# Node features in DRAM, a row ring of 30 batches, and two banks for the gates in a four-layer graph network

**Profile.** One profiled execution on the slowest core, in us unless ns is written; L12 is line 12 of the kernel. 1 busy time (PEld: TensorE's weight loads), 2 busy tenths in 40 slices (PEclk: granted clock), 3 DMA queues, 4 the chain that ended last, 5 costly groups with the idle time before them and its releaser, 6 DMA issues.

```text
span 17762.7 us, 239759 instructions
## 1 busy us (share of the span) xinstructions
PE 11686.9 (66%) x46175; PEld 9526.0 (54%) x46176; DVE 5716.4 (32%) x13026; ACT 1917.7 (11%) x5718; POOL 12382.8 (70%) x12861
## 2 busy tenths in 40 slices
PE   4666677766777667766676544655555555877799
PEld 3445455554555545554455433544444444866788
DVE  3222333333333233332333333222232234222255
ACT  0000110001000020001222133000000001000000
POOL 7777667776677757776577762777777775777565
PEclk5555555555555555555555555555555555555555
DMA  2111111112111111111111110111111112433322
GB/s 51 37 37 38 46 45 39 39 38 51 38 39 39 37 51 39 39 39 42 42 30 30 29 26 15 30 29 29 35 30 29 29 29 48 91 78 79 75 65 65
DMA packets 814027, 753.54 MB, mean 42 GB/s; under 512 B 452062, under 2 KB 502959, under 8 KB 813568
## 3 DMA queue, kind: packets, MB, share of 16 engines
q0 software_dynamic: 400544, 411.38, 13.2%
q1 hardware_dynamic: 280224, 175.70, 3.9%
q10 hardware_dynamic: 133056, 164.42, 2.6%
HBM read 524.87 MB, written 225.75 MB: 42 GB/s over the span
## 4 chain that ended last, share of the span: by engine, by line
POOL 46%; issue 21%; DMA 13%; PE 11%; DVE 3%; DVEq 2%; ACT 2%; SPq 1%; ACTq 0%; POOLq 0%
POOL RINGF L430 46%; DMA RINGF<-tab_gated,IDX 7%; PE ps L614 5%; DMA RINGF<-tab_gcn,IDX 4%; PE ps L686 2%; DMA RINGF<-tab_gin,IDX 2%; DVEq L967 2%; DMA RINGF<-tab_edge,IDX 1%; PE ps L733 1%; PE ps L742 1%; PE ps L699 1%; PE ps L610 1%; PE ps L684 1%; SPq L333 1%; ACT TEMP L522 0%
## 5 line engine op out<-in xcount | busy, mean ns | idle before, releaser
L430 POOL DMA_INDIRECT RINGF<-tab_gated,IDX x6252 | 5919.8, 947 | 2439.5 <-issue 1771.3
L614 PE MATMUL ps<-RINGF,OH 128*128 (+1 forms) x26560 | 5853.4, 415 | 1458.0 <-SPq L330 1457.8
L614 PEld LDWEIGHTS ps<-RINGF,OH 128*128 128x128 f32 x26560 | 5605.3, 323 | 2146.2 <-issue 2146.2
L430 POOL DMA_INDIRECT RINGF<-tab_gcn,IDX x3126 | 2960.1, 947 | 1335.5 <-issue 964.6
L956 DVE TENSOR_TENSOR A<-A,ps 128x640 f32 x1162 | 954.4, 821 | 6712.9 <-PE ps L614 6695.9
L931 DVE TENSOR_TENSOR OH<-ps,DLOC 128x1280 f32<-128x1280 f32 x1328 | 1969.5, 1483 | 0.3
L610 PE MATMUL ps<-ZERO 1*128 1x325 bf16 x2656 | 901.1, 438 | 1588.1 <-issue 1570.8
L430 POOL DMA_INDIRECT RINGF<-tab_edge,IDX x1563 | 1479.2, 946 | 611.9 <-issue 445.9
L430 POOL DMA_INDIRECT RINGF<-tab_gin,IDX x1563 | 1489.4, 953 | 504.2 <-issue 444.0
L699 PE MATMUL ps<-WT,TEMP 65*128 65x256 f32 x2112 | 1013.1, 631 | 350.4 <-ACT TEMP L500 350.4
L610 PEld LDWEIGHTS ps<-ZERO 1*128 1x128 bf16 x2656 | 172.1, 99 | 1942.2 <-issue 1917.9
(11 more groups left out here) (194 smaller groups left out, 8034.5 us busy)
## 6 DMA issues: line engine op xcount, KB each, us to landing
tab_gated<-TEMP ACTq DMA_DIRECT2D x528, 256.0 KB
RINGF<-tab_gated,IDX POOLq DMA_INDIRECT x6252
TEMP<-dloc_dram SPq DMA_DIRECT2D x166, 320.0 KB
kept<-OH SPq DMA_DIRECT2D x166, 320.0 KB, 3.0
RINGF<-kept SPq DMA_DIRECT2D x166, 320.0 KB, 2.9
RINGF<-tab_gcn,IDX POOLq DMA_INDIRECT x3126
RINGF<-tab_gin,IDX POOLq DMA_INDIRECT x1563
RINGF<-tab_edge,IDX POOLq DMA_INDIRECT x1563
```

The lines of the kernel that those rows point to most:

```text
L430: nc.gpsimd.indirect_dma_start(out=RINGF[:, at:at + D], out_offset=None, in_=table, in_offset=bass.IndirectOffsetOnAxis(ap=index[:, k:k + ...
L614: return nc.tensor.matmul(ps[:, base:][:, bass.ds(place, width)], onehots_, rows_, start=False, stop=False, skip_group_check=True)
```

**Timings so far.**

| | before |
|---|---|
| median of three runs | 17740.01 us |
| the profiled execution | 17764.47 us |
| its span | 17762.7 us |
| POOL busy | 12382.8 us (70%) |
| PE busy | 11686.9 us (66%) |
| DVE busy | 5716.4 us (32%) |
| ACT busy | 1917.7 us (11%) |

**Task.**

```
h = relu(layernorm(x)); x += relu(relu((h + sum_dst relu(h[src])) @ W1 + b1) @ W2 + b2)   # GIN
h = relu(layernorm(x)); x += gated(h)                                                     # 4 steps of a GRU
h = relu(layernorm(x)); x += gcn(relu(gcn(h)))                                            # two graph convolutions
h = relu(layernorm(x)); x += mean_dst leaky(batchnorm([h[dst], h[src] - h[dst]] @ W + b)) # over all edges
return x
```

**Modification.**

- X leaves SBUF. The start loads x into a part of RINGF (X0). In GIN and MIXED ACT fetches a chunk of x from DRAM into XIN at lag 0 (`fetch`), two positions before DVE adds it; in GIN and LAST ACT stores the new x (`store`) to x_gin and x_last. In MIXED the sum is copied to FEAT, where LAST reads it. The last stage loads x_last into a part of RINGF (X3), ahead of the kept rows, and adds the result there.
- RING is 30 in its place. Gather's waits and SP's loops follow from it.
- The gates have banks 5 and 6 in turn; ps_t and ps_t2 share bank 4. PE's gates for slot s wait for mix of slot s - 2; turn also waits for an earlier copied2, and turn2 for copied of its own position.
- XS, CEN and LN have two buffers. `scaled` is a stage of its own, at lag 3 in GIN and MIXED and 1 in LAST, and stands ahead of the stage with centre.
- The order of stages is new on PE, ACT and DVE; sigmoid and tanh are two stages on ACT.

The diff, cut to these:

```diff
-RING = 20
+RING = 30
...
-        ps_t, ps_t2 = bank(4)[:, 0:CH * P], bank(6)[:, 0:CH * P]
-        ps_gate = bank(5).rearrange("p (c f) -> p c f", c=CH)
+        ps_t, ps_t2 = bank(4)[:, 0:CH * P], bank(4)[:, CH * P:]
+        ps_gate = [bank(5 + k).rearrange("p (c f) -> p c f", c=CH) for k in range(2)]
...
+            for h in range(2):
+                sp.wait_ge(x_out[h], SLOTS * 16)
+            sp.dma_start(X3, x_last[:, 0:NB, :]).then_inc(x3_in, 16)
             groups_apart(sp, load_kept)
...
+            def fetch(table, turn):
+                def stage(s, odd, i, tail):
+                    c = act.value_load(CHUNK[:, bass.ds(s, 1)], min_val=0, max_val=NB + CH)
+                    if later(s, 2) or turn:
+                        act.wait_ge(s_xs, turn * SLOTS + s - 1)
+                    nc.scalar.dma_start(XIN[:, odd, :, :], chunk_of(table, c)).then_inc(x_come[odd], 16)
+                return stage
+
+            def store(table, turn):
+                def stage(s, odd, i, tail):
+                    c = act.value_load(CHUNK[:, bass.ds(s, 1)], min_val=0, max_val=NB + CH)
+                    act.wait_ge(s_xs, turn * SLOTS + s + 1)
+                    nc.scalar.dma_start(chunk_of(table, c), XS[:, odd, :, :]).then_inc(x_out[odd], 16)
                 return stage
...
-            positions(act, no_groups, (1, hidden), (4, typed(GIN)), (0, copied(GIN, D)), (2, root(0)),
-                      (3, copied2(GIN, ACT.Copy)), (4, send(GIN, tab_gated[1], TYPES * D, s_typed, GIN)))
+            positions(act, no_groups, (1, hidden), (0, copied(GIN, D)), (4, typed(GIN)),
+                      (4, send(GIN, tab_gated[1], TYPES * D, s_typed, GIN)), (3, copied2(GIN, ACT.Copy)), (2, root(0)),
+                      (2, store(x_gin, 0)), (0, fetch(x, 0)))
...
-                positions(act, no_groups, (1, gates(n)), (3, typed(n)), (0, copied(n, P)), (2, copied2(n, ACT.Copy)),
-                          (3, send(n, tab_gated[(n + 1) % 2], TYPES * D, s_typed, n)))
-            positions(act, no_groups, (1, gates(MIXED)), (0, copied(MIXED, P)), (2, root(1)),
-                      (3, copied2(MIXED, ACT.Copy)), (4, send(MIXED, tab_gcn[0], D, s_conv, 0)))
+                positions(act, no_groups, (1, gates(n)), (0, copied(n, P)), (1, bent(n)), (3, typed(n)),
+                          (3, send(n, tab_gated[(n + 1) % 2], TYPES * D, s_typed, n)), (2, copied2(n, ACT.Copy)))
+            for h in range(2):
+                act.wait_ge(x_out[h], SLOTS // 2 * 16)
+            positions(act, no_groups, (3, root(1)), (1, gates(MIXED)), (0, copied(MIXED, P)),
+                      (1, bent(MIXED)), (3, copied2(MIXED, ACT.Copy)), (0, fetch(x_gin, 1)),
+                      (4, send(MIXED, tab_gcn[0], D, s_conv, 0)))
...
-            positions(act, no_groups, (0, root(2)), (1, copied2(LAST, ACT.Copy)),
+            positions(act, no_groups, (1, copied2(LAST, ACT.Copy)), (0, root(2)), (0, store(x_last, 2)),
                       (2, send(LAST, tab_edge, D, s_conv, 2)))
...
+                    if later(s, lag + 1) or n:
+                        pe.wait_ge(s_copied2, n * SLOTS + (max(0, s - lag) if isinstance(s, int) else s - lag))
...
+                    if lag is not None:
+                        turns = min(s + lag + 1, SLOTS) if isinstance(s, int) else s + lag + 1
+                        pe.wait_ge(s_copied, n * SLOTS + turns)
...
-                    if n == MIXED and later(s):
-                        pe.wait_ge(s_ln, SLOTS * 3 + s * 3 - 2)
+                    if n == MIXED and later(s, 2):
+                        pe.wait_ge(s_xs, SLOTS + s - 1)
                     else:
-                        pe.wait_ge(s_feat, n * SLOTS + s)
+                        pe.wait_ge(s_feat, n * SLOTS if n == MIXED else n * SLOTS + s - 1)
...
-                positions(pe, products(n, D, SLOT, D), (3, make(n, ps_type, PITCH, WT[:, :], s_typed, n)),
-                          (1, gates(n)), (0, turn(n, P)), (2, turn2(n)))
+                positions(pe, products(n, D, SLOT, D), (1, gates(n)), (0, turn(n, P, 2)),
+                          (3, make(n, ps_type, PITCH, WT[:, :], s_typed, n)), (2, turn2(n, 2)))
...
-            positions(dve, sum_edges(MIXED), (0, pick(MIXED, False)), (2, mix_last), (1, pre(MIXED)),
-                      (2, scale_last(MIXED, 1)), (4, convolved(MIXED, 0, 4)))
+            positions(dve, sum_edges(MIXED), (0, pick(MIXED, False)), (3, scaled(MIXED, 1, False)), (2, mix_last),
+                      (1, pre(MIXED)), (4, convolved(MIXED, 0, 4)))
...
-            positions(dve, sum_edges(LAST), (0, last_in), (2, edge_out))
+            positions(dve, sum_edges(LAST), (1, scaled(LAST, 2, False)), (0, last_in), (2, edge_out))
```

More of the change, by code:

```diff
@@ L634, in products, with turn @@
                 return span
-            def turn(n, width):
+            def turn(n, width, lag):
                 def stage(s, odd, i, tail):
@@ L646, in turn, with turn2 @@
                 return stage
-            def turn2(n):
+            def turn2(n, lag=None):
                 def stage(s, odd, i, tail):
@@ L1001, in scaled @@
-            def scaled(n, turn, s, odd, feat):
-                dve.wait_ge(s_root, turn * SLOTS + s + 1)
-                V.reciprocal(LN[:, 3, :], LN[:, 2, :]).then_inc(s_ln, 1)
-                dve.wait_ge(s_ln, (turn * SLOTS + s) * 3 + 3)
-                by = LN[:, 3, :].unsqueeze(2).broadcast_to([P, CH, D])
-                if feat is not None:
-                    V.scalar_tensor_tensor(feat, CEN, 0.0, by, ALU.max, ALU.mult)
-                if later(s, 2) or n:
-                    dve.wait_ge(s_turned2, n * SLOTS + s - 1)
-                    dve.sem_inc(dve_go, 1)
-                V.scalar_tensor_tensor(NEXT[:, odd, :, :], CEN, 0.0, by, ALU.max, ALU.mult).then_inc(s_feat, 1)
@@ L1013, in after_mlp, with centre @@
-            def after_mlp(s, odd, i, tail):
-                c = chunk(s)
-                xs = chunk_of(X, c)
-                dve.wait_ge(s_hidden, s + 1)
-                V.scalar_tensor_tensor(XS[:, :, :], ps_x, 0.0, xs, ALU.max, ALU.add).then_inc(s_ln, 1)
-                centre(0, s, xs)
-                scaled(GIN, 0, s, odd, feat_of(c))
+            def centre(turn, s, odd):
+                at = turn * SLOTS + s
+                dve.wait_ge(s_xs, at + 1)
+                V.tensor_reduce(LN[:, odd, 0, :], XS[:, odd, :, :], AX_X, ALU.add).then_inc(s_sum, 1)
+                dve.wait_ge(s_sum, at + 1)
+                V.scalar_tensor_tensor(CEN[:, odd, :, :], LN[:, odd, 0, :].unsqueeze(2).broadcast_to([P, CH, D]),
+                                       -1.0 / D, XS[:, odd, :, :], ALU.mult, ALU.add).then_inc(s_cen, 1)
@@ new lines, in scaled, with stage @@
+            def scaled(n, turn, feat):
+                def stage(s, odd, i, tail):
+                    into = feat_of(chunk(s)) if feat else None
+                    dve.wait_ge(s_root, turn * SLOTS + s + 1)
+                    V.reciprocal(LN[:, odd, 3, :], LN[:, odd, 2, :]).then_inc(s_rstd, 1)
+                    dve.wait_ge(s_rstd, turn * SLOTS + s + 1)
+                    dve.sem_inc(dve_go, 1)
+                    by = LN[:, odd, 3, :].unsqueeze(2).broadcast_to([P, CH, D])
+                    if feat:
+                        V.scalar_tensor_tensor(into, CEN[:, odd, :, :], 0.0, by, ALU.max, ALU.mult)
+                    if later(s, 2) or n:
+                        dve.wait_ge(s_turned2, n * SLOTS + s - 1)
+                        dve.sem_inc(dve_go, 1)
+                    V.scalar_tensor_tensor(NEXT[:, odd, :, :], CEN[:, odd, :, :], 0.0, by, ALU.max, ALU.mult
+                                           ).then_inc(s_feat, 1)
+                return stage
@@ new lines, in after_mlp @@
+            def after_mlp(s, odd, i, tail):
+                dve.wait_ge(s_hidden, s + 1)
+                dve.sem_inc(dve_go, 1)
+                if later(s, 2):
+                    dve.wait_ge(x_out[odd], i * 16)
+                    dve.sem_inc(dve_go, 1)
+                dve.wait_ge(x_come[odd], i * 16 + 16)
+                V.scalar_tensor_tensor(XS[:, odd, :, :], ps_x[odd], 0.0, XIN[:, odd, :, :], ALU.max, ALU.add
+                                       ).then_inc(s_xs, 1)
+                centre(0, s, odd)
@@ L1110, in edge_out @@
                 V.tensor_copy(feat_of(c), ps_vu[:, :, D:P]).then_inc(s_conv, 1)
-            positions(dve, sum_edges(GIN), (0, pick(GIN, True)), (2, after_mlp))
+            positions(dve, sum_edges(GIN), (0, pick(GIN, True)), (3, scaled(GIN, 0, True)), (2, after_mlp))
             for n in GATED:
@@ L1233, in _ @@
             link(V.tensor_tensor(SUMS, SUMS, over_f(CNT), ALU.mult))
-            V.tensor_tensor(X[:, 0:NB, :], X[:, 0:NB, :], SUMS, ALU.add).then_inc(result, 1)
+            dve.wait_ge(x3_in, 16)
+            V.tensor_tensor(X3, X3, SUMS, ALU.add).then_inc(result, 1)
 def kernel(**inputs):
```

138 lines of the change are left out of this document (73 added, 65 removed).

**Outcome.** Faster: a run takes 4.1% less time than it did.

The changed kernel takes 17006.1 us (median of 4 runs, 17004.9 to 17007.2) against 17741.9 for the kernel before (4 runs, 17739.3 to 17744.3): a ratio of 0.9585, 95% interval 0.9569 to 0.9602. The forecast was 17045.2, range 16955 to 17200.

The account below looks back on a forecast made before the run. POOL, busy almost wholly with gathers, was taken as the bound. Stops of 441.3 and 222.5 us plus gaps of 38, less 7 at the end, made 694.8 us off 17740.0: 17045.2 us, range 16955 to 17200.

Parts of the forecast that it names:

- Stops: POOL's waits before gather 201: five vanish with a ring of 30, 441.3 us; the sixth, in CONV, gives 222.5 of 284.1.
- MIXED's tail: Positions after MIXED's last edge group: 9.5 us each instead of 11.6, with gates no longer waiting for mix.
- Rival (1): MIXED's tail gains nothing, as fetch joins the chain or root waits for its table: 17153 us, chance 0.18.
- Rival (2): MIXED's tail gains more, 8.2 us a position or less, so the sixth stop is gone: 16984 us, chance 0.12.
- Gaps: POOL's waits between passes for the next table: 38 us less together, between 0 and 60, from shorter tail positions.
- End: Last stage: loading X3 ahead of the first kept load costs 7 us, bounds 0 and 12.
- The catch-up: PE works off its lead while edges come: 18.6 us a position, 20.2 at no gain, against POOL's 25.0 for 20 rows.
- Rival (4): PE doesn't work off the lead in GATED and MIXED; slower than before beyond 22.9 us a position; chance 0.03.
- The marker: Sign named beforehand: SP still waiting for gathers late in each pass would show that PE caught up.
- Rival (5): Gathers get longer as DVE's tail work falls on them; 56 ns a gather loses all the gain; chance 0.02.

Follow-up runs that it names:

- order2: Changed kernel with ACT's send (one position later) and fetch in MIXED moved ahead of the copy of hidden rows and tanh: 16937.0 us, 0.9546 of the kernel before.
- x3late: Changed kernel with the load of X3 issued from ACT's queue after 20 groups of last-stage products, instead of from SP ahead of the kept loads: 16998.6 us.
- ringonly: Changed kernel with the old order of stages, single gate bank and old scale lag put back, keeping x in DRAM and the ring of 30: 17324.8 us.
- bankwait: Changed kernel with PE's gates waiting again for mix of the slot just before, both gate banks still in use: 18358.4 us, 1.0348 of the kernel before.
- copies run: Changed kernel with six more fp32 128x256 SBUF copies on VectorE in each position of the three GATED passes: 17062.2 us in its one execution.

**Why the prediction was right, and where it was not.**

**Stops.** As forecast: five gone, the sixth cut by 220.1 against 222.5. CONV's lead fell from 534.8 to 438.8, 96.0 against 97.

**MIXED's tail.** 9.36 us between two sends against 9.5, by the chain that was summed. Rival (1) is out, and the 2.8 us that the Trainium skill (ScalarE: Activation LUTs, What ACT_TABLE_LOAD costs) would add for two drains, an estimate from its figures, are not there: with two table loads a position, of 1.28 us each, root to root is 9.41 and all of it is accounted for without a drain. The wait of 2.32 us ahead of the tanh could have hidden one of the two, but the trace shows no idle time around either load. Rival (2), below 8.2 us a position, is not what this change does, but what order2 does: 6.96 us and 16937.

**Gaps: the term that was mis-sized.** 71.1 us against 38. GIN's tail position costs 5.27 us and not 6, GATED's 4.2 and not 5.4, LAST's 4.4 to 4.5 and not 5 to 5.6. Groups on ACT, of 2100 to 2300, 4080 to 4200 and 14080 to 14200:

```profile
L510 ACT ACTIVATE TEMP<-ps 64x256 f32<-64x256 f32 x38 | 14.3, 377 | 23.2 <-PE ps L697 20.8 <-ACT TEMP L570 2.4
...
L532 ACT ACTIVATE TEMP<-ps 128x256 f32<-128x256 f32 x28 | 10.5, 375 | 9.4 <-PE ps L728 9.4
...
L510 ACT ACTIVATE TEMP<-ps 64x256 f32<-64x256 f32 x27 | 10.2, 377 | 62.3 <-PE ps L697 62.3
```

The forecast of 5.4 in GATED lay above a floor of 4.7, PE's busy time a position. That floor was read at a mean granted clock of 0.61, and it went with the clock. In the changed kernel's GATED tails the granted clock is 0.90, the four gated matmuls of a position take 1.03 us where it is 1.00, against 1.91 where it is 0.50, and PE is busy for only 3.3 us a position (the stretch is in the last section). Where the clock stays at 0.50 the floor holds: in seven traces with the new order and the relaxed wait, the ten positions of the GATED tails that lie wholly at 0.50 cost 4.69 us each, those wholly at 1.00 cost 4.25 to 4.27 on the mean.

In GATED the whole closed chain was gone, not a part of it: three gaps fell by 14.9, 14.7 and 14.9 where 7 each were forecast. Most of that is the chain. From 7.1 to 4.69 us a position would have given 12 of the 15, by an estimate in proportion; the rest needs the higher clock. GIN's gap fell by 8.5 against 4.5, MIXED's by 15.7 against 10.5, EDGE's by 2.6 against 2. Together the gaps give 33 of the 39 us by which the forecast was too slow. CONV's stop and the end take 4 back, and the other 10 lie in no term: they are the gathers that are shorter by medians too, less the 2 us by which the median of before came out higher.

**End.** 8.4 against 7; the load of X3 is the cause (x3late).

**The catch-up: a step that failed and was not seen in the time.** Two numbers were wrong. A position's allowance is not 25.0 us. That is the time of 20 gathers, but of the 1660 places in groups only 1563 are rows, so 83 positions have 1952 us, 23.5 each. And the changed position costs not 18.6 us but nearly what it did: 20.49 us between two sends (GATED 1, 2450 to 2850) after 20.68 (2750 to 3250), where my count of matmuls had given 20.2. PE's timeline in GATED 1, after, then before:

```profile
2603.80 0.66 PE L680 MATMUL ps<-IDENT,TEMP 128*128 128x128 f32 x2 [1.19 <-DVE TEMP L1025]
...
2606.05 0.61 PE L697 MATMUL ps<-IDENT,TEMP 128*64 128x128 f32 x2
2610.27 0.70 PE L643 MATMUL ps<-ZERO 1*128 1x325 bf16 x2 [3.61 <-issue]
```

```profile
2814.76 0.58 PE L684 MATMUL ps<-BG,ONE 65*128 65x512 bf16 x1 [3.34 <-DVE TEMP L1046]
...
2819.48 0.70 PE L610 MATMUL ps<-ZERO 1*128 1x325 bf16 x2 [1.58 <-issue]
```

In these positions PE stands idle 3.34 + 1.58 = 4.92 us before and 1.19 + 3.61 = 4.80 after. On the mean of the two stretches it is 5.8 us before (3.35 for mix, 1.80 ahead of the first group, 0.62 ahead of the second) and 5.2 after (1.08 ahead of turn, 3.87 and 0.26). The wait for mix went, and idle time ahead of the first group took its place. I counted half of the wait as gained, 1.65 us, and left the other out; 0.2 us were gained. What the 3.87 us hang on was not tested. They end with "issue", and turn2, the last stage ahead of the groups, now waits for ACT's copy of turn, so that PE's sequencer comes later to the addresses of the next group. ringonly, without that wait and with the old order, has 1.75 us there, and bankwait, with it, 3.17.

With the true numbers the leads of before, 335 us, could not have been worked off in the old order: 335 + 1726 = 2061 is more than 1952 and a gap, and ringonly shows just that, 144 us of it. That "five stops go whole" came true was luck as far as my reasoning goes, because of something that I had priced only for the gaps and for CONV. The shorter tail positions also shorten the leads. PE's first groups after the change begin 246.8 us into GATED 1 and some 198 into GATED 2, where 274 is what the old order could bear. The first group of GATED 2:

```profile
4253.44 0.70 PE L643 MATMUL ps<-ZERO 1*128 1x325 bf16 x2 [1.29 <-issue]
```

Rival (4) was then nearer than its 0.03. A position, with its share of the tail, begins to cost time not from 20.8 us at a lead of 347, but from (2000 - lead) / 83, where 2000 is 1952 and the old gap of 48: 21.7 at a lead of 198, 20.3 at 318. In bankwait, at 23.56, it came about.

**The marker.** I wrote that SP's waits for gathers late in a pass would show that PE had caught up. They don't: over the last 206 us of GATED 2's gathers SP waits 195.1 us for them in the changed kernel, and 183.3 over the last 206 of that pass in bankwait, where the next table came 321 us after the last gather. In both SP follows the gathers and not PE. The gap behind the pass is what tells it.

**Rival (5)** stayed out of this change, but is real in small: 20 ns a gather for six copies a position. The sentence of the Trainium skill (SBUF — State Buffer, SBUF: two separate sides) fits the copies run, which gives it a size; that the shared port is what lengthens the gathers was not shown.

**What to carry to other kernels.**

A stop of the bottleneck engine can lie inside a time that another engine needs anyway; so, before a stop is counted as gain, add up the other engine's own work from its first step to the result that the next pass waits for, here lead + 1726 us against 1952 and a gap of 48. Where an engine issues DMAs and steps in one order, put those that nothing in the chain needs into the place where it waits: two lines moved were worth 69 us. Shortening a tail pays twice, in the gap and in the lead of the next pass. And PE's busy time is a floor only for the granted clock at which it was read.
